# A graph attention layer: first group in halves, last row sums and one remainder in four on VectorE

## The chip, the cores and the metric
One core of one Trainium2 chip. The time is the device time of one execution in microseconds; each kernel is run several times and the median is given. The engines are TensorE (PE, and PEld for its weight loads), VectorE (DVE), ScalarE (ACT), GpSimd (POOL) and SyncE (SP), which here only issues transfers.

## The reference
With N = 4096 nodes and 128 features, x (N x 128, float32) and adj (N x N, int32, zeros and ones, about 0.2% ones, and ones on the diagonal):

```
h   = max(layernorm(x), 0)
Wh  = h @ W;  s1 = Wh @ a1;  s2 = Wh @ a2
e   = leaky_relu(s1[:, None] + s2[None, :], 0.2)
att = softmax(where(adj > 0, e, -9e15), axis=1)
out = x + elu(att @ Wh)
```

## The kernel before
**The idea.** exp(leaky_relu(s1 + s2)) is exp(s1) exp(s2) where s1 + s2 is positive and the same with 0.2 s1 and 0.2 s2 where it is not. So the N x N matrix needs only two masks: entries of adj with a positive sum (mask a) and with a negative sum (mask b). The masks are 8-bit, and TensorE multiplies them by rows Y that hold Wh times exp(s2) (or exp(0.2 s2)), with that factor itself as column 129. Each row is kept as two float16 halves, high and remainder, so one matmul moves 2 x 129 = 258 columns. Wh scaled by the factors is `prod`, float32, in a ring of three groups; the high half is its copy as float16 (ScalarE, `high`, L886), the remainder is `prod` minus that copy.

**Groups, slots, halves.** The 4096 rows are 8 groups of 512, each of four slots of 128 rows. The main stage runs over eight output groups; each has four blocks b of 128 output rows and two halves hf of the 32 source slots, so eight parts r. One part is 16 slots x 2 masks = 32 matmuls (`sum_a` at L1080, `sum_b` at L1084). In output group 0 parts 2 and 3 are split into quarters, and the order of the parts is `FIRST_ORDER`. Group 0 and the first step of group 1 are written out; groups 1 to 6 are a loop, entered after a flag is read, and group 7 is its written-out last.

**VectorE** makes for each part a code of adj (`code_edges`, L441, 128 x 2048), then mask b by AND with the signs (`mask_b`, L449, 128 x 512 as 32-bit words), then mask a by XOR (`mask_a`, L453). It adds up the results of finished blocks (`add_sums`, L629) after ScalarE has scaled mask b's sums (`scale_sums`, L938, which releases `partB_ready`). **ScalarE** makes the signs of s1 + s2 for 512 columns of each of the 32 slots (`signs`, L871).

**The opening stage** works through the eight source groups g: statistics of x, transposition on TensorE (L1034 for groups 0 and 1, L1043 and L1044 for the rest), ReLU copy to `hT` on ScalarE (`store_hT`, L866), projection (`project`, L1064), reading s1 and s2 (`read_s12`, L462), exponentials on ScalarE (`factors`, L881), two small products `fr` (L472), `prod` on VectorE (`scale_rows`, L476), `high` on ScalarE, and the four remainders on GpSimd (L389; for g = 7 in one VectorE operation, L600). The signs of output group 0 are made between these, and VectorE slips in the codes and masks of its first parts. `factors(g)` waits until the ring's buffer is free: until the remainders of group g - 3 are made and its rows summed.

**The row mean.** A row of adj without an edge gets the mean of Wh. So TensorE sums the rows of `prod` times `invf` (one over the factor) over all groups into `p_mean` (`sum_rows`, L1053, four matmuls of 128 columns). The sums of groups 6 and 7 stand inside output group 0, behind parts 0 and 1. VectorE reads the result at L744, ahead of `add_sums(0, 0)`; it also waits there for `e_ready`, for the half sums of part 2 and for `partB_ready`.

**Behind that** VectorE's order is written out: L744, `add_sums(0, 0)`, three small operations, codes and masks of part 5, `add_sums(0, 1)`, codes and masks of part 6, `choose_path` (the flag), four signs of output group 1 (`first_signs(G - 1, 2, 1)`, L489), codes and masks of part 7, `add_sums(0, 2)`, codes of part (1, 0), and its masks with the codes of (1, 1) between them.

Every engine executes its own list in order and waits on semaphores. SyncE's transfers of adj wait for the codes that free a tile (`v_ready`). GpSimd issues the transfer of the s1 row and later the output.

Of the kernel before, what the change touches and what calls it, by code (L numbers as in the profile page):

```python
# [6 lines left out]
def build(nc, x, adj, adjT, W, a1, a2, out):  # L7
    f32, i32 = mybir.dt.float32, mybir.dt.int32
    f16, u8, i8, fp8 = mybir.dt.float16, mybir.dt.uint8, mybir.dt.int8, mybir.dt.float8e4
    ALU = mybir.AluOpType  # L10
# [3 lines left out]
    N, D = x.shape  # L14
# [38 lines left out]

    AHEAD = 4
# [13 lines left out]
    with ctx:  # L68
# [20 lines left out]
        partB = WhM[:, 0:B * 2 * C].rearrange("p (s c) -> p s c", s=B)  # L89
        both = WhM[:, B * 2 * C:2 * B * 2 * C].rearrange("p (s c) -> p s c", s=B)  # L90
        num = WhM[:, 4 * B * C:5 * B * C].rearrange("p (s c) -> p s c", s=B)
        hp = WhM[:, 5 * B * C:5 * B * C + B * D].rearrange("p (s d) -> p s d", s=B)
# [81 lines left out]

        p_mean = PB[0][:, 3 * P:4 * P]
# [24 lines left out]
        h_act_ready = sem("h_act_ready")  # L200
        h_transposed = sem("h_transposed")
# [12 lines left out]
        mean_summed = sem("mean_summed")  # L214
        mean_ready = sem("mean_ready")
# [15 lines left out]
        y_ready = sem("y_ready")  # L231
        minus_ready = sem("minus_ready")
# [114 lines left out]
        def _(pool):  # L347
# [36 lines left out]
            for g in range(G - 1):  # L384
# [25 lines left out]
            with pool.Else():  # L410
                pool.wait_ge(y_ready, S - B)
# [4 lines left out]
        def _(dve):  # L416
# [10 lines left out]
            def normalise_first():  # L427
                dve.wait_ge(rstd_ready, 1)
                for b in range(B):
# [35 lines left out]
            def scale_rows(g):  # L465
# [5 lines left out]
                if g >= ROWS:  # L471
# [5 lines left out]
                                  factor.to_broadcast([P, B, 2, D]), ALU.mult).then_inc(prod_ready, 1)  # L477

# [76 lines left out]
            row_moments(3)  # L555

            for g in range(G):
                scale_rows(g)
                dve.reciprocal(invf[:, g, :], prod[:, g % RING, :, 0, D]).then_inc(inv_ready, 1)

# [12 lines left out]

                if g == 0:
# [24 lines left out]
            dve.wait_ge(y_ready, S - B)  # L599
# [97 lines left out]
            def step(w, r, last, read=True):  # L697
# [5 lines left out]
                if r in (0, 2) and read:  # L703
                    add_sums(w - 1, r // 2 + 2)
# [33 lines left out]
            masks(0, 4)  # L738
            dve.wait_ge(e_ready, 1)

            dve.wait_ge(mean_summed, G)
# [11 lines left out]
            add_sums(0, 1)  # L753
            code_edges(0, 6)
            masks(0, 6)
            choose_path()
            dve.wait_ge(wh_done, G)
            dve.wait_ge(row_done, ROWS)
            first_signs(G - 1, 2, 1)
# [91 lines left out]
        def _(act):  # L851
# [8 lines left out]
            for a in (1, 0):  # L860
                act.activation(warep[:, a, :], ones[:, :], ACT.Copy,
                               scale=Wext[:, D + a:D + a + 1]).then_inc(warep_ready, 1)

# [41 lines left out]
            store_hT(0)  # L905
# [68 lines left out]
            signs(1, 18, S - B - 1)  # L974
            signs(1, S - B - 1, S - B, 1 + B)
# [35 lines left out]
        def _(pe):  # L1011
# [241 lines left out]
```

## Time and profile before

| | us |
|---|---|
| median of 3 runs | 278.36 (277.78 to 278.63) |
| profiled execution, its time | 278.56 |
| profiled execution, its span | 276.9 |
| TensorE busy | 267.5 (97% of the span) |
| VectorE busy | 244.9 (88%) |
| ScalarE busy | 190.3 (69%) |
| GpSimd busy | 44.5 (16%) |

The span is from the first to the last instruction; the time of the same execution holds 1.7 us more. Times in the rows below are microseconds from the start of the span. A busy figure of one engine says how long it worked in a stretch, not that it was what the others waited for.

### The profile page before, as it was taken

Reading aid. Unit: us, or ns where it says so; the run is one execution under the profiler, and the core shown is the slowest. Engines: PE = TensorE matmul, PEld = TensorE weight load, DVE = VectorE, ACT = ScalarE, POOL = GpSimd, SP = SyncE. Lnnn points to the kernel's source line nnn. Section 1 sums busy time; section 2 is a strip of 40 time slices with the busy share of each in tenths; the row PEclk is TensorE's granted clock in tenths of the full one; section 3 lists DMA queues with packets and bytes.
Section 4 is the critical chain, followed back from the end, with each engine's and each line's share of the span. In section 5 each row is a group of like instructions: output and inputs, shape, how many; then the busy total and the mean of one; then the engine's idle time right before and its main releaser. Section 6 shows DMA issues by size and latency. Waiting matters only on the chain.

```text
span 276.9 us, 6655 instructions
## 1 busy us (share of the span) xinstructions
PE 267.5 (97%) x2317; PEld 233.5 (84%) x2317; DVE 244.9 (88%) x498; ACT 190.3 (69%) x331; POOL 44.5 (16%) x68
## 2 busy tenths in 40 slices
PE   7999999999999999999999999999999999999991
PEld 6888988888788888888888888888888888888880
DVE  5799999799999989987999789978997899789973
ACT  2599998679999877777777777777777778001020
POOL 5289992030000100010001000100010000100000
PEclk9999999999999999999999999999999999999997
DMA  7999708079998896887788868888789868100100
GB/s 237 417 436 438 308 0 305 0 289 424 424 336 321 337 367 253 322 343 277 289 305 341 301 272 305 310 331 303 296 310 334 303 246 329 76 2 0 40 25 19
DMA packets 7525, 73.18 MB, mean 264 GB/s; under 512 B 902, under 2 KB 1556, under 8 KB 3028
## 3 DMA queue, kind: packets, MB, share of 16 engines
q1 hardware_dynamic: 6624, 69.47, 65.9%
q0 software_dynamic: 736, 3.42, 3.2%
q8 instruction: 10, 0.16, 0.2%
q10 hardware_dynamic: 148, 0.07, 0.1%
q14 instruction: 7, 0.06, 0.1%
HBM read 70.85 MB, written 2.11 MB: 263 GB/s over the span
## 4 chain that ended last, share of the span: by engine, by line
PE 85%; DVE 8%; ACT 3%; issue 2%; DVEq 0%; POOL 0%; ACTq 0%; POOLq 0%
PE PB L1084 19%; PE PA L1080 19%; PE PR L1084 19%; PE TP L1080 19%; DVE V L441 2%; PE PJ L1015 2%; PE PB L1053 2%; ACT T_mem L871 1%; DVE WhM L476 1%; PE PT L1064 1%; DVE BT L449 1%; PE PJ L1064 1%; DVE WhM L629 1%; PE TP L1044 1%; PE TP L1043 1%
## 5 line engine op out<-in xcount | busy, mean ns | idle before, releaser
L871 ACT ACTIVATE T_mem<-s1row,s (+1 forms) x244 | 153.7, 709 | 1.5 <-issue 1.0
L1080 PE MATMUL PA<-Y,V 128*128 128x258 f16 x512 | 115.4, 272 | 0.7 <-DVE V L453 0.7
L1084 PE MATMUL PB<-Y,BT 128*128 128x258 f16 x512 | 115.4, 273 | 0.0
L1080 PE MATMUL TP<-Y,V 128*128 128x258 f16 x512 | 113.7, 272 | 0.1
L1084 PE MATMUL PR<-Y,BT 128*128 128x258 f16 x512 | 113.6, 273 | 0.0
L441 DVE TENSOR_SCALAR V<-adj_sb 128x2048 uint8<-128x2048 int32 x64 | 78.8, 1231 | 14.2 <-PE PR L1084 9.6
L1080 PEld LDWEIGHTS PA<-Y,V 128*128 128x128 fp8e4 x512 | 50.1, 98 | 8.2 <-issue 0.9
L1080 PEld LDWEIGHTS TP<-Y,V 128*128 128x128 fp8e4 x512 | 50.1, 98 | 7.6 <-issue 0.4
L1084 PEld LDWEIGHTS PB<-Y,BT 128*128 128x128 fp8e4 x512 | 49.5, 97 | 7.5
L1084 PEld LDWEIGHTS PR<-Y,BT 128*128 128x128 fp8e4 x512 | 49.5, 97 | 7.5
L453 DVE TENSOR_TENSOR V<-V,BT 128x512 int32<-128x512 int32 x62 | 43.2, 696 | 0.2
L449 DVE TENSOR_TENSOR BT<-V,T_mem 128x512 int32<-128x512 int32 x62 | 42.8, 691 | 0.3 <-DVE V L441 0.2
L407 POOL DMA_DIRECT2D out<-scratch x7 | 7.6, 1092 | 192.2 <-DVE scratch L663 192.2
L938 ACT ACTIVATE WhM<-PB,E 128x258 f32<-128x258 f32 x16 | 7.6, 475 | 26.9 <-PE PB L1084 26.9
L938 ACT ACTIVATE WhM<-PR,E 128x258 f32<-128x258 f32 x16 | 7.6, 473 | 23.5 <-PE PR L1084 23.5
L389 POOL TENSOR_TENSOR Y<-WhM,Y 128x258 f16<-128x258 f32 x28 | 21.7, 805 | 0.0
L947 ACT ACTIVATE scratch<-scratch 128x128 f32<-128x128 f32 x4 | 1.2, 310 | 15.7 <-DVE scratch L685 15.7
L363 POOL TENSOR_TENSOR rstd<-rstd,minushalf 128x4 f32<-128x4 f32 x8 | 10.0, 1255 | 0.6
L420 DVE BATCH_NORM_STATS2 stats<-x_sb 128x6 f32<-128x128 f32 x32 | 6.9, 277 | 3.4 <-DMA x_sb<-in_x 3.4
L886 ACT ACTIVATE Y<-WhM 128x1032 f16<-128x1032 f32 x8 | 8.5, 1068 | 1.7 <-DVE WhM L476 1.6
L629 DVE SCALAR_TENSOR_TENSOR WhM<-TP,E,WhM 128x258 f32<-128x258 f32 x16 | 7.7, 480 | 2.2 <-PE TP L1080 1.7
L1044 PE MATMUL TP<-negident,mv 128*128 128x128 f32 x48 | 9.3, 275 | 0.0
(117 smaller groups left out, 193.0 us busy)
## 6 DMA issues: line engine op xcount, KB each, us to landing
adj_sb<-in_adjT SPq DMA_DIRECT2D x30, 2048.0 KB, 7.7
adj_sb<-in_adjT SPq DMA_DIRECT2D x4, 1024.0 KB, 9.8
x_sb<-in_x SPq DMA_DIRECT2D x8, 256.0 KB, 4.0
out<-scratch POOLq DMA_DIRECT2D x7, 256.0 KB, 3.2
s1row<-s_rows POOLq DMA_DIRECT2D x1, 1536.0 KB, 10.8
out<-scratch SPq DMA_DIRECT2D x4, 64.0 KB, 2.0
BT<-in_W ACTq DMA_DIRECT2D x1, 64.0 KB, 3.3
BT<-in_a ACTq DMA_DIRECT2D x2, 0.5 KB
```

The source lines that it names most:

```text
L363: pool.tensor_tensor(rstd[:, slots(w)], rstd[:, slots(w)], minushalf[:, slots(w)], ALU.pow).then_inc(rstd_ready, 1)
L389: pool.tensor_tensor(Y[:, g * B + b, :, C:2 * C], prod[:, g % RING, b], Y[:, g * B + b, :, 0:C], ALU.subtract).then_inc(y_ready, 1)
L441: dve.tensor_scalar(V[:, r % R, :], adj_sb[:, b, hf * HC:(hf + 1) * HC], 0.0, float(EDGE), ALU.is_gt, ALU.mult).then_inc(v_ready, 1)
L449: dve.tensor_tensor(half_words(BT, r), half_words(V, r), signs, ALU.bitwise_and).then_inc(bt_ready, 1)
L453: dve.tensor_tensor(half_words(V, r), half_words(V, r), half_words(BT, r), ALU.bitwise_xor).then_inc(at_ready, 1)
L629: dve.scalar_tensor_tensor(both[:, b, :], PA[b % 2][:, 0:2 * C], E[:, 0, bass.ds(w * B + b, 1)], partB[:, b, :], ALU.mult, ALU.add).then_i ...
L871: act.activation(T8[:, (w + 1) % 2, s, :], s1row[:, bass.ds(w * GC, GC)], ACT.Sign, bias=s12[:, s, 1:2]).then_inc(signs_ready, count)
L886: act.activation(y_half(g, 0), prod[:, g % RING], ACT.Copy).then_inc(high_ready, 1)
L938: act.activation(partB[:, b, :], PB[b % 2][:, 0:2 * C], ACT.Copy, scale=E[:, 1, bass.ds(w * B + b, 1)]).then_inc(partB_ready, 1)
L1044: t = nc.tensor.matmul(TP[:, b * P:(b + 1) * P], mv[:, s, 0:1].to_broadcast([P, P]), negident[:, :], start=False, stop=True)
L1080: return nc.tensor.matmul(PA[b % 2][:, 0:2 * C], fp8_slot(V, r, s % HS), Y[:, s, 0, :], start=s == 0, stop=s == S - 1)
L1084: return nc.tensor.matmul(PB[b % 2][:, 0:2 * C], fp8_slot(BT, r, s % HS), Y[:, s, 1, :], start=s == 0 and not beside, stop=s == S - 1)
```

## The change
- The first group's h is normalised, transposed and stored in halves of two slots. TensorE writes the second half into another bank (`p_first`). Its filler matmuls behind the transposition go, and the s2 matmul starts on the first half.
- `spread_s1(0)` (the first s1 row) moves ahead of `project(1)`; its copy by ScalarE and the order of `factors` and `store_hT` move accordingly. The statistics of group 3 move behind the first `scale_rows`.
- `sum_rows(w - 2)` stands in each turn of the opening stage; the sums of groups 6 and 7 leave TensorE. VectorE multiplies those two groups by `invf`, adds them, and adds up the four slots; TensorE sums the result over partitions with one 128-column matmul behind part 6, and VectorE adds that to `meanS`.
- For g from 2 to 6 VectorE makes the fourth slot's remainder (`last_remainder`, 258 elements, behind `read_s12(g + 1)`), and GpSimd three. `pool_slots` counts GpSimd's.
- The four signs of output group 1 that VectorE made go to ScalarE, which makes all 32 (10, 2, 12 and 8 between the `scale_sums`).
- `masks(1, 0)` stands ahead of `code_edges(1, 1)`.
- The buffers `both`, `partB`, `num` and `hp` move within `WhM`, so that groups 6 and 7 stay in the ring for longer.

```
+    SHARED = 2
...
-        partB = WhM[:, 0:B * 2 * C].rearrange("p (s c) -> p s c", s=B)
-        both = WhM[:, B * 2 * C:2 * B * 2 * C].rearrange("p (s c) -> p s c", s=B)
+        both = WhM[:, 4 * B * C:6 * B * C].rearrange("p (s c) -> p s c", s=B)
+        partB = WhM[:, 6 * B * C:8 * B * C].rearrange("p (s c) -> p s c", s=B)
...
+        def pool_slots(groups):
+            return groups * B - max(0, groups - SHARED)
+        def last_rows(k):
+            return prod[:, (G - 2 + k) % RING, :, 0, 0:D]
...
@@ GpSimd
-                for b in range(B):
+                for b in range(B if g < SHARED else B - 1):
...
@@ VectorE
+            def last_remainder(g):
+                dve.wait_ge(high_ready, g + 1)
+                s = g * B + B - 1
+                dve.tensor_tensor(Y[:, s, :, C:2 * C], prod[:, g % RING, B - 1], Y[:, s, :, 0:C],
+                                  ALU.subtract).then_inc(last_y_ready, 1)
...
-            normalise_first()
+            normalise_first((0, 1))
             dve.wait_ge(wa_step, 2)
             dve.tensor_reduce(Wext[:, D:D + 2], wa_prod, AX.X, ALU.add).then_inc(wa_step, 1)
+            normalise_first((2, 3))
...
             read_s12(0)
-            row_moments(3)
             for g in range(G):
                 scale_rows(g)
                 dve.reciprocal(invf[:, g, :], prod[:, g % RING, :, 0, D]).then_inc(inv_ready, 1)
+                if g == 0:
+                    row_moments(3)
...
                 if g + 1 < G:
                     read_s12(g + 1)
+                if SHARED <= g < G - 1:
+                    last_remainder(g)
...
             code_edges(0, 4)
             masks(0, 4)
+            dve.wait_ge(y_ready, S - (G - 1 - SHARED))
+            dve.wait_ge(last_y_ready, G - 1 - SHARED)
+            for k in range(2):
+                dve.wait_ge(prod_ready, G - 1 + k)
+                dve.wait_ge(inv_ready, G - 1 + k)
+                dve.tensor_tensor(last_rows(k), last_rows(k), per_slot(invf[:, G - 2 + k, :], D), ALU.mult).then_inc(rows_step, 1)
             dve.wait_ge(e_ready, 1)
-            dve.wait_ge(mean_summed, G)
+            dve.wait_ge(mean_summed, G - 2)
...
             add_sums(0, 1)
+            dve.wait_ge(rows_step, 2)
+            dve.tensor_tensor(last_rows(0), last_rows(0), last_rows(1), ALU.add).then_inc(rows_step, 1)
+            for k, n in enumerate((2, 1)):
+                dve.wait_ge(rows_step, 3 + k)
+                dve.tensor_tensor(last_rows(0)[:, 0:n, :], last_rows(0)[:, 0:n, :], last_rows(0)[:, n:2 * n, :],
+                                  ALU.add).then_inc(rows_step, 1)
             code_edges(0, 6)
             masks(0, 6)
             choose_path()
-            first_signs(G - 1, 2, 1)
             code_edges(0, 7)
             masks(0, 7)
             add_sums(0, RT)
             code_edges(1, 0)
+            masks(1, 0)
+            code_edges(1, 1)
+            dve.wait_ge(last_mean_summed, 1)
             dve.wait_ge(mean_ready, 1)
-            dve.wait_ge(dve_signs, 2 * DVE_SIGNS + B)
-            step(1, 0, False, False)
+            dve.scalar_tensor_tensor(meanS[:, 0:D], PX[:, 0:D], 1.0 / N, meanS[:, 0:D], ALU.mult,
+                                     ALU.add).then_inc(mean_ready, 1)
...
@@ ScalarE
+            repeat_wa(1)
+            store_first()
+            repeat_wa(0)
             normalise(1)
+            factors(0)
             store_hT(1)
-            factors(0)
+            act.wait_ge(row_done, 1)
+            act.activation(s1row[:, 0:GC], p_row, ACT.Copy).then_inc(row_stored[0], 1)
+            high(0)
             factors(1)
-            high(0)
             store_hT(2)
             high(1)
-            act.wait_ge(row_done, 1)
-            act.activation(s1row[:, 0:GC], p_row, ACT.Copy).then_inc(row_stored[0], 1)
...
-            signs(1, 0, 7)
+            signs(1, 0, 10)
             act.wait_ge(e_ready, 1)
             scale_sums(0, 0, True)
-            signs(1, 7, 9)
+            signs(1, 10, 12)
             scale_sums(0, 1, True)
-            signs(1, 9, 18)
+            signs(1, 12, 24)
             scale_sums(0, RT, True)
+            signs(1, 24, S)
...
@@ TensorE
-            turn_h(0)
-            keep_busy(PJ[:, 0, :], 2)
-            pe.wait_ge(hT_ready, 1)
+            turn_first()
+            pe.wait_ge(first_hT_ready, 1)
             pe.wait_ge(warep_ready, 1)
             nc.tensor.matmul(p_s2, warep[:, 1, :], columns(0, SHIFT_COLS), start=True, stop=True).then_inc(s2_spread, 1)
             project(0)
...
+            turn_h(1)
+            spread_s1(0)
             project(1)
...
             for w in range(ROWS, G):
                 turn_x(w)
+                sum_rows(w - 2)
                 project(w)
...
-                    if first and r == 0:
-                        sum_rows(G - 2)
-                        sum_rows(G - 1)
...
+                    if first and r == R + 2:
+                        pe.wait_ge(rows_step, 5)
+                        pe.wait_ge(mmB_ready, 1)
+                        nc.tensor.matmul(PX[:, 0:D], ones[:, :], last_rows(0)[:, 0, :], start=True,
+                                         stop=True).then_inc(last_mean_summed, 1)
```

## Rows read from the trace of the kernel before

**Rows 1.** The page: busy shares of TensorE; the chain that ended last, by engine.
```profile
PE 267.5 (97%) x2317; PEld 233.5 (84%) x2317; DVE 244.9 (88%) x498; ACT 190.3 (69%) x331; POOL 44.5 (16%) x68
...
PE 85%; DVE 8%; ACT 3%; issue 2%; DVEq 0%; POOL 0%; ACTq 0%; POOLq 0%
```

**Rows 2.** The view of stretches: busy us and (instructions) by engine, granted clock, DMA.
```profile
core 0: us, PE busy (x) PEld busy (x) DVE busy (x) ACT busy (x) POOL busy (x), PEclk, DMA share, GB/s
...
53.54:70.27 16.73, 15.96 (x140) 13.32 (x139) 16.13 (x31) 14.41 (x25) 2.98 (x2) 1.00 0.81 323
70.27:270.71 200.44, 200.40 (x1792) 174.20 (x1792) 180.34 (x314) 135.38 (x230) 7.64 (x7) 1.00 0.71 264
```

**Rows 3.** The timeline of TensorE: start us, duration us, line, tiles, [idle ahead].
```profile
38.15 0.27 PE L1080 MATMUL PA<-Y,V 128*128 128x258 f16 x1
...
41.73 1.05 PE L1053 MATMUL PB<-WhM,invf 128*128 128x128 f32 x8
42.62 0.27 PE L1080 MATMUL TP<-Y,V 128*128 128x258 f16 x1
...
58.13 0.38 PE L1162 MATMUL PT<-mmD,ones 2*128 2x2 f32 x2
58.44 0.28 PE L1080 MATMUL PA<-Y,V 128*128 128x258 f16 x1
...
65.88 0.27 PE L1080 MATMUL TP<-Y,V 128*128 128x258 f16 x1
...
70.27 0.27 PE L1080 MATMUL PA<-Y,V 128*128 128x258 f16 x1 [0.66 <-DVE V L453]
```

**Rows 4.** The timeline of VectorE, 51 to 70 us.
```profile
51.28 0.69 DVE L453 TENSOR_TENSOR V<-V,BT 128x512 int32<-128x512 int32 x1
53.54 0.29 DVE L744 TENSOR_SCALAR meanS<-PB 128x128 f32<-128x128 f32 x1 [1.57 <-ACT WhM L938]
...
59.73 0.69 DVE L453 TENSOR_TENSOR V<-V,BT 128x512 int32<-128x512 int32 x1
...
61.47 1.68 DVE L489 TENSOR_SCALAR T_mem<-s1row,stats 128x512 int8<-128x512 f32 x4
...
68.07 1.22 DVE L441 TENSOR_SCALAR V<-adj_sb 128x2048 uint8<-128x2048 int32 x1
69.21 0.68 DVE L453 TENSOR_TENSOR V<-V,BT 128x512 int32<-128x512 int32 x1
```

**Rows 5.** The timeline of ScalarE, 42 to 53 us.
```profile
42.75 1.08 ACT L886 ACTIVATE Y<-WhM 128x1032 f16<-128x1032 f32 x1 [1.61 <-DVE WhM L476]
...
46.28 4.38 ACT L871 ACTIVATE T_mem<-s1row,s 128x512 int8<-128x512 f32 x7
52.93 0.48 ACT L938 ACTIVATE WhM<-PB,E 128x258 f32<-128x258 f32 x1 [2.27 <-PE PB L1084]
```

**Rows 6.** The timeline of VectorE, 10 to 51 us.
```profile
10.36 0.42 DVE L550 TENSOR_REDUCE shift<-PR 128x1 f32<-128x256 f32 x1 [0.94 <-PE PR L1091]
...
12.84 1.23 DVE L476 TENSOR_TENSOR WhM<-PT,WhM 128x1024 f32<-128x1024 f32 x1 [0.49 <-ACT WhM L881]
...
26.39 0.64 DVE L472 TENSOR_TENSOR fr<-WhM,rstd 128x8 f32<-128x8 f32 x1
...
31.59 0.13 DVE L472 TENSOR_TENSOR fr<-WhM,rstd 128x8 f32<-128x8 f32 x1
...
37.13 1.11 DVE L449 TENSOR_TENSOR BT<-V,T_mem 128x512 int32<-128x512 int32 x1
38.28 1.04 DVE L453 TENSOR_TENSOR V<-V,BT 128x512 int32<-128x512 int32 x1
...
41.49 1.23 DVE L476 TENSOR_TENSOR WhM<-PJ,fr 128x1024 f32<-128x1024 f32 x1
...
46.57 1.23 DVE L600 TENSOR_TENSOR Y<-WhM,Y 128x1032 f16<-128x1032 f32 x1
...
50.55 0.69 DVE L449 TENSOR_TENSOR BT<-V,T_mem 128x512 int32<-128x512 int32 x1
```

**Rows 7.** The timeline of GpSimd, 33 to 43 us.
```profile
33.50 9.78 POOL L389 TENSOR_TENSOR Y<-WhM,Y 128x258 f16<-128x258 f32 x12
```

More of the change, by code:

```diff
@@ L425, in row_stats, with normalise_first @@
                     dve.bn_aggr(mv[:, s, 0:2], stats[:, s, :]).then_inc(mv_done, 1)
-            def normalise_first():
+            def normalise_first(slots):
                 dve.wait_ge(rstd_ready, 1)
-                for b in range(B):
+                for b in slots:
                     dve.tensor_scalar(h_sb[:, 0, b, :], x_sb[:, b, :], mv[:, b, 0:1], rstd[:, b:b + 1],
@@ L695, in finish_end, with step @@
                                          ALU.add).then_inc(last_res_ready, 1)
-            def step(w, r, last, read=True):
+            def step(w, r, last):
                 mask_b(w, r)
@@ L701, in step @@
                 mask_a(w, r)
-                if r in (0, 2) and read:
+                if r in (0, 2):
                     add_sums(w - 1, r // 2 + 2)
@@ L859, in _, with repeat_wa, store_first @@
             act.wait_ge(wa_step, 3)
-            for a in (1, 0):
+            def repeat_wa(a):
                 act.activation(warep[:, a, :], ones[:, :], ACT.Copy,
                                scale=Wext[:, D + a:D + a + 1]).then_inc(warep_ready, 1)
+            def store_first():
+                act.wait_ge(first_turned, 1)
+                act.activation(hT[:, 0:B // 2, :], TP[:, 0:GC // 2].rearrange("p (s q) -> p s q", s=B // 2),
+                               ACT.Relu).then_inc(first_hT_ready, 1)
+                act.wait_ge(h_transposed, 1)
+                act.activation(hT[:, B // 2:B, :], p_first.rearrange("p (s q) -> p s q", s=B // 2),
+                               ACT.Relu).then_inc(hT_ready, 1)
             def store_hT(w):
@@ L1025, in _, with turn_first @@
             pe.wait_ge(ident_ready, 1)
-            def turn_h(w):
-                if w:
-                    pe.wait_ge(h_act_ready, w * B)
-                    pe.wait_ge(hT_ready, w)
-                else:
-                    pe.wait_ge(h_ready, B)
+            def turn_first():
+                pe.wait_ge(h_ready, B // 2)
+                for b in range(B // 2):
+                    t = nc.tensor.transpose(TP[:, b * P:(b + 1) * P], h_sb[:, 0, b, :], ident[:, :])
+                t.then_inc(first_turned, 1)
+                pe.wait_ge(h_ready, B)
+                for b in range(B // 2):
+                    t = nc.tensor.transpose(p_first[:, b * P:(b + 1) * P], h_sb[:, 0, B // 2 + b, :], ident[:, :])
+                t.then_inc(h_transposed, 1)
+            def turn_h(w):
+                pe.wait_ge(h_act_ready, w * B)
+                pe.wait_ge(hT_ready, w)
+                pe.wait_ge(first_hT_ready, 1)
                 for b in range(B):
@@ L1097, in _ @@
             nc.tensor.matmul(PB0[:, :], zero.to_broadcast([1, P]), zero.to_broadcast([1, 512]), start=True, stop=False)
+            turn_h(1)
+            spread_s1(0)
             project(1)
             pe.wait_ge(negident_step, 2)
-            SUMMED = {3: (0,), 4: (1,), 5: (2,), 6: (3, 4), 7: (5,)}
             for w in range(ROWS, G):
                 turn_x(w)
-                if w == ROWS:
-                    spread_s1(0)
-                for g in SUMMED.get(w, ()):
-                    sum_rows(g)
+                sum_rows(w - 2)
                 project(w)
@@ L1115, in wait_for_half @@
                 if isinstance(w, int) and w == 0 and r < R:
-                    pe.wait_ge(y_ready, (hf + 1) * HS)
+                    pe.wait_ge(y_ready, pool_slots((hf + 1) * G // H) if hf == 0 else S - (G - 1 - SHARED))
+                    pe.wait_ge(last_y_ready, G // H - SHARED if hf == 0 else G - 1 - SHARED)
                     for k in range(ROWS):
```

30 lines of the change are left out of this document (17 added, 13 removed).

## The prediction
> **What bounds the kernel now.** The first thing to read is the page's shares [rows 1]: TensorE is busy 97% of the span and is 85% of the chain that ended last. That is an average over two stages. The stretches [rows 2] part them. From 70.27 to 270.71 us TensorE runs 1792 matmuls without a gap that counts (200.40 of 200.44 us), at a granted clock of 1.00, the 2.4 GHz level. The change touches nothing there, so that stretch and the 6.2 us behind it move as one block. The question is only when the first matmul of group 1 starts, now 70.27 [rows 3]; I call it F.
>
> Ahead of F, from 53.54 to 70.27, TensorE is busy 15.96 of 16.73 us and VectorE 16.13. TensorE pauses twice: the last half of group 0 starts at 65.88, right behind its masks, and F waits 0.66 us for VectorE's L453, which ends at 69.21 + 0.68 = 69.89 [rows 3, 4]. VectorE in turn was never idle from 53.54 on, and ahead of that it idled 1.57 us (51.97 to 53.54), waiting for ScalarE's L938 [rows 4, 5]. So F is set by VectorE: by the moment at which it begins L744 (53.54), and by what stands behind it. TensorE's own work counts only as a floor.
>
> **Part 1, row sums taken off TensorE.** Two sum_rows in group 0 (L1053) go. Each holds TensorE from 41.73 to 42.62 at the first, 0.89 us, together 1.78 us [rows 3]. One 128-column matmul comes in. The nearest row is L1162, two tiny matmuls that make a gap of 0.41 between 58.03 and 58.44; I take 0.3, bounds 0.1 and 0.6. One half is 32 matmuls: 38.15 to 41.73, 3.58 us. The floor for F is then the stream's start + 8 x 3.58 + 0.22 (two transposes) + 0.41 + 0.3 = start + 29.6. With today's start, 38.15, that is 67.7. It is not reached, because VectorE is later than that.
>
> **Part 2, VectorE's work behind the masks.** VectorE now does this:
> - Two products of 512 elements (last rows times invf) ahead of L744. A 512-element operation with both inputs in SBUF takes 0.69 us alone (L449 at 50.55) and the next starts 0.60 to 0.73 behind it [rows 6]; independent ones cost 0.60, so 1.20 together. They fall into the idle 1.57 us, which covers them if nothing else is late.
> - Three sums of 512, 256 and 128 elements ahead of code_edges(0, 6), each waiting for the one before. The 1032-element L600 takes 1.23 [rows 6], so an element costs (1.23 - 0.69)/520 = 1.04 ns; 256 take 0.42 and 128 take 0.29. With 0.03 for each dependence and 0.09 of overlap at the end: 0.72 + 0.45 + 0.20 = 1.37 us. Nothing hides them.
> - first_signs(7, 2, 1) goes: four signs at 61.47, 1.60 us of VectorE's time. masks(1, 0) now stands ahead of code_edges(1, 1), the 1.14 us L441 at 68.07 [rows 4].
> The masks of part 6 end today at 59.73 + 0.69 = 60.42. New, they end at 60.42 + 1.37 + s, s being the shift of L744. Behind them VectorE needs 69.89 - 60.42 = 9.47, less 1.60 and 1.14, 6.7 us, for the masks of (1, 0). TensorE needs 0.15 (part 7 today starts that much behind its masks) + 3.58 + 0.3 + 3.58 = 7.6 us from the same point. TensorE is now the longer of the two: the signs and the reordering give back no more than the wait at 65.88 and at F, and F = 60.42 + 1.37 + 7.6 + s = 69.4 + s. Entering group 1's loop may leave a gap of its own there (today 0.38 us lie between the end of L453 and F, against 0.15 at part 7), so 0 to 0.25 on top; I take none.
> ScalarE gets four signs more. One costs (4.38 - 0.10)/7 = 0.61 [rows 5], 2.44 together. ScalarE idles 2.27 and 1.58 us for TensorE in this stretch, the first shown in [rows 5], and these cover them. But three of the signs moved ahead of scale_sums(0, 0), which L744 waits for.
>
> **Part 3, one remainder of four on VectorE (groups 2 to 6).** This sets s. Let u be the shift of the last scale_rows (L476 at 41.49, [rows 6]). ScalarE's L886 follows it (42.75), 7 signs began at 46.28; ten end 10 x 0.61 later, at 52.4 + u, L938 takes 0.48, and L744 starts 0.13 behind: 53.0 + u. On VectorE alone, L744 could start at 51.88 + 1.20 + (u less 0.4) = 52.7 + u. ScalarE's chain is later, so s = u - 0.54.
> What makes up u:
> - Start: the first group in halves lets the s2 matmul begin on half of hT, about 0.6 us sooner, and four row statistics (0.78) go behind the first scale_rows (L476, 12.84). VectorE idles 0.94 us ahead of L550 [rows 6] and 0.85 more ahead of 12.84. The s1row copy also leaves ScalarE's busy stretch. I get 0.3 to 0.55 sooner at the third group: -0.4.
> - Five remainders of 258 elements: 0.69 - 254 x 1.04 ns = 0.43 alone, 0.34 each in a row: +1.7.
> - Waits. L449 at 37.13 takes 1.11 against 0.69 at 50.55, L453 at 38.28 1.04, and the tiny L472 0.64 at 26.39 against 0.13 at 31.59 [rows 6]; the long ones all fall while GpSimd makes remainders (twelve in a row from 33.50, 9.78 us, 0.81 each, [rows 7]). Over eleven such operations from 26.39 to 42.72 the excess is 3.6 us, 0.33 each. The new operation has both inputs in SBUF too. Four of the five meet a busy GpSimd: +1.3. Bounds: 0, and five whole GpSimd remainders of 0.65, 3.25.
> - Relief: GpSimd has five remainders fewer, about 4 us, so it falls idle between groups 5 and 6; the two masks at 37.13 and 38.28 lose their 0.77 of excess. A quarter of the other 2.4 us goes: 0.6. Idle of 0.15 and 0.12 us around 25 us is used up: 0.3. Together -1.7; bounds -0.3 and -2.5.
> u = -0.4 + 1.7 + 1.3 - 1.7 = 0.9, and s = 0.4.
>
> The Trainium skill, SBUF: State Buffer, "Who interferes with whom", has a rule that speaks against this part: a VectorE instruction with two SBUF inputs and a GpSimd instruction that reads SBUF exclude each other for a whole instruction, so work shared between the two isn't done side by side. The excess at 37.13 and 38.28 and its absence at 50.55 [rows 6] agree with it. If the new operations never met such a lock (and only the idle were given back), u would be -0.4 + 1.7 - 0.3 = 1.0 against 0.9: waits and relief offset each other, and the rule moves the range more than the sum.
>
> **The sum.** F = 69.4 + 0.4 = 69.8 against 70.27: 0.5 us sooner. The profiled execution's span becomes 276.4, its time 278.1 from 278.56. The median shown, 278.36, is 0.2 below that execution; 278.36 - 0.5 gives 277.9. The start of TensorE's stream does not enter: it moves to about 39.1 (ScalarE's hT of group 7 comes later with u), and the stall ahead of part 6 takes that up: 39.1 + 6 x 3.58 + 0.63 = 61.2, against masks at 62.2.
>
> **The rivals.**
> Cover wins (0.33). GpSimd, with fewer remainders, leaves VectorE free and most of the new operations find no collision: waits 0.5, relief 1.9, u = -0.4 + 1.7 + 0.5 - 1.9 = -0.1, s = -0.6 (ScalarE allows 52.9, VectorE 52.6). F = 68.8, 1.5 us sooner, 276.9. For it: 31.59 shows an operation among remainders without any excess. Against: GpSimd works almost without a pause from 20 to 43 us, and is behind by whole groups from 33.50.
> The shared stretch costs more (0.20): slower. The place is the remainder behind read_s12(g + 1), where GpSimd has just got the same group's work; each of VectorE's waits a whole GpSimd remainder, 0.65, the delayed factors delay ScalarE, and relief stays at 0.8. u = -0.4 + 1.7 + 3.25 - 0.8 = 3.7 less what ScalarE's slack takes, some 1.3: 2.4, s = 1.9, F = 71.3, 279.4. It decides for slower beyond u = 2.2. Against: on average 0.33 was waited, not 0.65.
> The change doesn't bring what it says (0.05): the moved signs make ScalarE late for masks(1, 1), and F and the half behind it wait. ScalarE would end its signs at 62.6 + 8 x 0.61 = 67.5, ahead of VectorE, so this is improbable; price 0.5 us, back to 278.4.
> My forecast (0.42): the parts nearly cancel, 0.0 to 0.8 us sooner.
>
> **How the numbers follow.** About 0.3% (0.84 us) is what a measurement of this kernel can tell from no change. The forecast's own range, from its u of 0.5 to 1.5, is 277.4 to 278.5. Faster by over 0.3% is the first rival and the near edge of the forecast, 0.36; slower by over 0.3% is the second and an edge, 0.21; the rest 0.43. The range reaches from 276.6 (the first rival with u down to -0.4) to 279.2, which leaves the outer halves of the second rival and a little of the first outside.
>
> **What would show it.** L744 at 53.9 (53.54 + s); masks of part 6 ending near 62.2, with TensorE waiting about 1 us ahead of it; no wait for VectorE ahead of F and F near 69.8; the new remainders at 0.43 to 1.1 us; L449 and L453 of part 1 back at 0.69. If the last scale_rows starts before 41.5, u was too high and the first rival holds; if after 43.7, the second. Should TensorE not wait ahead of part 6, its own work was the bound, and the row sums taken off it were worth what they took.

## The result and the profile after

The changed kernel takes 280.55 us (median of 4 runs, 280.27 to 280.87) against 278.41 (4 runs). The ratio is 1.0084, with a 95% interval of 1.0069 to 1.0099: slower by 2.1 us, where 0.5 us faster was forecast. The profiled execution took 280.27 us, 1.7 more than the one before (278.56); its span is 278.6.

From the page of the kernel after, busy shares and the engines' shares of the chain that ended last (against [rows 1]):

```profile
PE 265.0 (95%) x2299; PEld 230.5 (83%) x2299; DVE 249.1 (89%) x505; ACT 192.8 (69%) x336; POOL 41.5 (15%) x63
...
PE 75%; DVE 14%; issue 5%; ACT 4%; DVEq 1%; POOL 0%; POOLq 0%
```

TensorE worked 2.5 us less and the kernel lasted longer; the chain lies 10 points less on TensorE and 6 more on VectorE.

The view of stretches of the kernel after, cut at L778 (the old L744), at the start of part (1, 0), at the start of part (1, 1), and at the end of the stream (against [rows 2]):

```profile
core 0: us, PE busy (x) PEld busy (x) DVE busy (x) ACT busy (x) POOL busy (x), PEclk, DMA share, GB/s
55.60:71.39 15.79, 15.01 (x132) 12.87 (x133) 15.27 (x29) 14.06 (x24) 1.95 (x2) 1.00 0.80 314
71.39:75.92 4.53, 3.74 (x34) 3.04 (x32) 3.00 (x6) 4.32 (x8) 0.00 (x0) 1.00 1.00 394
75.92:272.79 196.87, 196.82 (x1760) 171.09 (x1760) 178.09 (x312) 131.80 (x225) 7.64 (x7) 1.00 0.71 262
```

The long stretch has again no gap that counts. All of the loss lies ahead of it: it ends 2.08 us later than before (272.79 against 270.71). What stands behind it, the last sums and the output, took 5.8 us here and 6.2 before, so the span grew by 1.7 only; in the other runs that end takes 5.9 to 6.2, with no order in it. The timeline of TensorE, kernel after (L1140 is the old L1080; against [rows 3]):

```profile
39.87 0.27 PE L1140 MATMUL PA<-Y,V 128*128 128x258 f16 x1
...
56.38 0.27 PE L1140 MATMUL PA<-Y,V 128*128 128x258 f16 x1 [1.76 <-issue]
...
60.36 0.28 PE L1140 MATMUL PA<-Y,V 128*128 128x258 f16 x1
...
64.02 0.27 PE L1140 MATMUL TP<-Y,V 128*128 128x258 f16 x1
...
67.59 0.38 PE L1221 MATMUL PT<-WhM,ones 128*128 128x128 f32 x2
67.81 0.27 PE L1140 MATMUL TP<-Y,V 128*128 128x258 f16 x1
...
71.39 0.27 PE L1140 MATMUL PA<-Y,V 128*128 128x258 f16 x1
...
75.92 0.27 PE L1140 MATMUL PA<-Y,V 128*128 128x258 f16 x1 [0.79 <-DVE V L470]
```

The first row is the stream's start, then parts 4, 5 and 6, the new matmul of the row sums, part 7, (1, 0) and (1, 1). F, the start of (1, 0), went from 70.27 to 71.39, 1.12 us. There is no wait at F itself; but there is a new one ahead of (1, 1), 74.97 to 75.92, 0.95 us. Together 2.07 us, the shift of the stream's end within 0.01.

The timeline of VectorE, kernel after (L493 is scale_rows, L499 the new remainders, L772 the two products, L778 the first meanS, L805 the second; against [rows 4] and [rows 6]):

```profile
11.07 1.23 DVE L493 TENSOR_TENSOR WhM<-PT,WhM 128x1024 f32<-128x1024 f32 x1 [0.65 <-ACT WhM L932]
...
21.46 0.80 DVE L499 TENSOR_TENSOR Y<-WhM,Y 128x258 f16<-128x258 f32 x1
...
25.87 0.81 DVE L499 TENSOR_TENSOR Y<-WhM,Y 128x258 f16<-128x258 f32 x1
...
32.00 0.41 DVE L499 TENSOR_TENSOR Y<-WhM,Y 128x258 f16<-128x258 f32 x1
...
36.52 0.80 DVE L499 TENSOR_TENSOR Y<-WhM,Y 128x258 f16<-128x258 f32 x1
...
41.12 0.81 DVE L499 TENSOR_TENSOR Y<-WhM,Y 128x258 f16<-128x258 f32 x1
...
44.10 1.22 DVE L493 TENSOR_TENSOR WhM<-PJ,fr 128x1024 f32<-128x1024 f32 x1
...
54.05 1.29 DVE L772 TENSOR_TENSOR WhM<-WhM,invf 128x512 f32<-128x512 f32 x2
55.60 0.29 DVE L778 TENSOR_SCALAR meanS<-PB 128x128 f32<-128x128 f32 x1 [0.26 <-ACT WhM L991]
...
63.18 0.69 DVE L470 TENSOR_TENSOR V<-V,BT 128x512 int32<-128x512 int32 x1
...
70.39 1.22 DVE L458 TENSOR_SCALAR V<-adj_sb 128x2048 uint8<-128x2048 int32 x1
71.53 0.28 DVE L805 SCALAR_TENSOR_TENSOR meanS<-PT,meanS 128x128 f32<-128x128 f32 x1
73.34 0.69 DVE L466 TENSOR_TENSOR BT<-V,T_mem 128x512 int32<-128x512 int32 x1 [1.53 <-ACT T_mem L921]
```

The last scale_rows starts at 44.10 instead of 41.49: u = 2.61. The five remainders take 0.80, 0.81, 0.41, 0.80 and 0.81. L778 starts at 55.60 instead of 53.54: s = 2.06. The masks of part 6 end at 63.18 + 0.69 = 63.87. Behind the second meanS operation VectorE idles 1.53 us, which it never did there before.

ScalarE in the same stretch (L937 is `high`, L991 the scaling; against [rows 5]):

```profile
45.35 1.08 ACT L937 ACTIVATE Y<-WhM 128x1032 f16<-128x1032 f32 x1 [2.31 <-DVE WhM L493]
...
48.88 6.22 ACT L921 ACTIVATE T_mem<-s1row,s 128x512 int8<-128x512 f32 x10
55.01 0.46 ACT L991 ACTIVATE WhM<-PB,E 128x258 f32<-128x258 f32 x1
```

Ten signs follow the late L937 without a pause, and L991 stands right behind them, no longer waiting for TensorE as at 52.93 in [rows 5].

And the chain of waits of the kernel after, 71.6 to 72.7 us; DVEq is VectorE's sequencer, which reads the flag and branches:

```profile
71.62 0.21 DVE meanS L805
71.83 0.03 issue
71.85 0.55 DVEq L810
72.41 0.04 issue
72.44 0.22 DVEq L810
72.66 0.03 issue
72.69 0.04 DVEq L810
```

The view of waits names ScalarE's L921 as releaser of the mask at 73.34, but ScalarE's 32nd sign had ended at 69.66. The chain shows the real reason: reading the flag (L810) begins only when the meanS operation has ended, because a wait for it stands ahead. In the kernel before, the same chain has the reading (L769) at 68.79 to 69.25, while the code that began at 68.07 was still running.

### The profile page after: what moved, and what is told of

Same layout as the page of the kernel before. It is cut to its first block, busy times and chain, and to the rows that moved or that the text cites. A ratio compares the mean times of both kernels' runs of the same rounds, so it can differ in the third digit from the quotient of the medians.

```text
span 278.6 us, 6631 instructions
## 1 busy us (share of the span) xinstructions
PE 265.0 (95%) x2299; PEld 230.5 (83%) x2299; DVE 249.1 (89%) x505; ACT 192.8 (69%) x336; POOL 41.5 (15%) x63
## 4 chain that ended last, share of the span: by engine, by line
PE 75%; DVE 14%; issue 5%; ACT 4%; DVEq 1%; POOL 0%; POOLq 0%
PE PR L1144 18%; PE TP L1140 18%; PE PB L1144 17%; PE PA L1140 17%; DVE V L458 4%; ACT T_mem L921 3%; PE PJ L1066 2%; DVE BT L466 1%; DVE stats L437 1%; DVE Y L499 1%; DVE V L470 1%; DVE T_mem L512 1%; DVE fr L489 1%; DVE WhM L656 1%; ACT scratch L943 1%
## 5 line engine op out<-in xcount | busy, mean ns | idle before, releaser
L921 ACT ACTIVATE T_mem<-s1row,s (+1 forms) x248 | 156.2, 709 | 2.7 <-issue 2.3
L1140 PE MATMUL PA<-Y,V 128*128 128x258 f16 x512 | 115.4, 272 | 2.6 <-issue 1.8
L1140 PE MATMUL TP<-Y,V 128*128 128x258 f16 x512 | 113.7, 272 | 0.0
L458 DVE TENSOR_SCALAR V<-adj_sb 128x2048 uint8<-128x2048 int32 x64 | 79.2, 1238 | 13.4 <-PE PR L1144 9.2
L1140 PEld LDWEIGHTS PA<-Y,V 128*128 128x128 fp8e4 x512 | 50.1, 98 | 10.5 <-issue 3.2
L1140 PEld LDWEIGHTS TP<-Y,V 128*128 128x128 fp8e4 x512 | 50.1, 98 | 7.4 <-issue 0.2
L991 ACT ACTIVATE WhM<-PR,E 128x258 f32<-128x258 f32 x16 | 7.5, 471 | 23.5 <-PE PR L1144 23.5
L991 ACT ACTIVATE WhM<-PB,E 128x258 f32<-128x258 f32 x16 | 7.6, 472 | 23.1 <-PE PB L1144 23.1
L406 POOL TENSOR_TENSOR Y<-WhM,Y 128x258 f16<-128x258 f32 x23 | 20.5, 922 | 1.2 <-ACT Y L937 1.2
L937 ACT ACTIVATE Y<-WhM 128x1032 f16<-128x1032 f32 x8 | 8.6, 1074 | 3.5 <-DVE WhM L493 3.5
L1103 PE MATMUL TP<-ident,x_sb 128*128 128x128 f32 x48 | 9.3, 275 | 0.0
## 6 DMA issues: line engine op xcount, KB each, us to landing
s1row<-s_rows POOLq DMA_DIRECT2D x1, 1536.0 KB, 10.8
```

Source lines behind the costliest of these rows:

```text
L458: dve.tensor_scalar(V[:, r % R, :], adj_sb[:, b, hf * HC:(hf + 1) * HC], 0.0, float(EDGE), ALU.is_gt, ALU.mult).then_inc(v_ready, 1)
L921: act.activation(T8[:, (w + 1) % 2, s, :], s1row[:, bass.ds(w * GC, GC)], ACT.Sign, bias=s12[:, s, 1:2]).then_inc(signs_ready, count)
L991: act.activation(partB[:, b, :], PB[b % 2][:, 0:2 * C], ACT.Copy, scale=E[:, 1, bass.ds(w * B + b, 1)]).then_inc(partB_ready, 1)
L1103: nc.tensor.matmul(TP[:, b * P:(b + 1) * P], x_sb[:, s, :], ident[:, :], start=True, stop=False)
L1140: return nc.tensor.matmul(PA[b % 2][:, 0:2 * C], fp8_slot(V, r, s % HS), Y[:, s, 0, :], start=s == 0, stop=s == S - 1)
```

## The experiments

Theory A: VectorE is late, by the five remainders, and the late L778 sets F. Theory B: the remainders are covered, and the row sums moved to VectorE, with the wait behind them, are the cost.

**1. All remainders on GpSimd.** In the changed kernel:

```
-    SHARED = 2
+    SHARED = 7
```

> The changed kernel, but GpSimd again makes all four remainders of every group. Theory A (VectorE is late because of the five remainders: they occupy it 3.25 us, and the last scale_rows starts 2.6 us later than before): the last scale_rows starts near 41.3 instead of 44.10, meanS (L778) near 53.0 instead of 55.60, part (1, 0) near 68.9 instead of 71.39, with a wait of 0.8 us left ahead of part (1, 1): 277.8. Theory B (the row sums on VectorE and the wait ahead of the branch are what costs, and the remainders are covered by idle time on the way): part (1, 0) moves by under 1 us, time 279.5 or more.

Measured: 278.76 us (ratio 1.0028, 1.0017 to 1.0038), 1.8 us less than the changed kernel (1.6 by the two ratios, as the kernel before took 278.18 beside this run and 278.41 beside the changed one). L777 (meanS) at 54.13, part (1, 0) 3.58 us behind 66.34, at 69.92, and 0.96 us lost ahead of (1, 1). So the direction is A's, but the size is not: the last scale_rows stands at 42.53, not at 41.3. Timeline of VectorE, experiment 1 (L489 is the old L472, L458 the old L441, L512 the old L489):

```profile
14.59 1.23 DVE L493 TENSOR_TENSOR WhM<-PJ,WhM 128x1024 f32<-128x1024 f32 x1
...
18.39 0.52 DVE L489 TENSOR_TENSOR fr<-WhM,rstd 128x8 f32<-128x8 f32 x1
...
20.18 1.67 DVE L458 TENSOR_SCALAR V<-adj_sb 128x2048 uint8<-128x2048 int32 x1
...
28.68 2.91 DVE L512 TENSOR_SCALAR T_mem<-s1row,stats 128x512 int8<-128x512 f32 x4
...
42.53 1.22 DVE L493 TENSOR_TENSOR WhM<-PJ,fr 128x1024 f32<-128x1024 f32 x1
```

Without any remainder of its own in groups 2 to 6 VectorE is still 1.04 us later than before at the last scale_rows, although the second one, at 14.59, was sooner than before (14.89). Between these two it lost 1.34 us. The excess is in three operations: L489 0.52 against 0.13 us, the code at 20.18 1.67 against 1.20, the four signs 2.91 against 2.08; together 1.69, of which other places gave some back.

**2. The late wait.** In the changed kernel the wait for the corrected meanS goes into the group's sum_parts:

```
-            dve.wait_ge(mean_ready, 2)
...
+                dve.wait_ge(mean_ready, 2)
```

> The changed kernel, but VectorE's wait for the corrected meanS stands inside the group's sum_parts and no longer ahead of the reading of the flag. Theory A (the wait empties VectorE's queue, so that 1.5 us of reading the flag, branching and entering the loop lie bare, and TensorE waits 0.95 us ahead of part (1, 1)): VectorE's gap between the meanS operation and mask b of (1, 1) falls from 1.53 to under 0.6, TensorE has no wait there, 279.6. Rival (the signs on ScalarE, which the view names as releaser, or the transfers are what it waited for): the gap stays, 280.5.

Measured: 279.94 us (1.0067, 1.0053 to 1.0081), 0.6 less, but the interval overlaps that of the changed kernel; the trace decides. VectorE begins mask b of (1, 1) 0.42 us behind the start of the meanS operation (72.20, 72.62), and TensorE has no wait there. Timeline of VectorE, experiment 2 (L806 the second meanS operation):

```profile
72.20 0.28 DVE L806 SCALAR_TENSOR_TENSOR meanS<-PT,meanS 128x128 f32<-128x128 f32 x1
72.62 0.69 DVE L466 TENSOR_TENSOR BT<-V,T_mem 128x512 int32<-128x512 int32 x1
```

The edit leaves the signs and the transfers as they are, and the gap went, so the rival falls. From the start of the first meanS operation to the start of the last 16 matmuls it is 214.27 us here and 215.22 in the changed kernel, 0.95 less.

**3. Both.**

> Both edits: all remainders on GpSimd and the late wait. Theory A: the gains add, part (1, 0) near 68.9 and no wait behind it: 277.0, below the kernel before by 1.4. Theory B, or a third bound that appears: not below 278.0.

Measured: 277.80 us (0.9988, 0.9979 to 0.9997). The two gains add (278.76 - 277.80 = 0.96 from the late wait, the size of the gap), but 277.0 was missed by the same 0.8 us as in experiment 1: meanS at 53.98, part (1, 0) at 69.77.

**4. The remainders alone,** on the kernel before.

```
-                for b in range(B):
+                for b in range(B if g < SHARED else B - 1):
...
+                if SHARED <= g < G - 1:
+                    last_remainder(g)
```

> The kernel before with one edit: VectorE makes the fourth remainder of groups 2 to 6. Theory A: the last scale_rows starts 2.5 to 3.0 later than 41.49, TensorE's stream about 1.9 later, and L744 with it: 280.2. Theory B: within 0.5 of the kernel before.

Measured: 279.49 us (1.0051, 1.0036 to 1.0066), 1.3 slower. The last scale_rows at 43.55 (+2.06), TensorE's stream at 39.31 (+1.16), meanS at 54.71 (+1.17). So the remainders are not covered, and that half of theory B is out; A holds, with both terms expected too large. B's other half, the wait, is true (0.96 us in experiment 3), and its row sums turn out to be no cost (experiment 11).

**5. GpSimd writes and reads nothing.** In the changed kernel, groups 2 to 6 (GpSimd's three remainders of each of these groups are left out of the result):

```
-                        pool.tensor_tensor(Y[...], prod[...], Y[...], ALU.subtract)
+                        pool.memset(Y[:, g * B + b, :, C:2 * C], 0.0)
```

> The changed kernel, but in groups 2 to 6 GpSimd sets its three remainders to zero instead of making them, so that it writes and reads nothing (this leaves the remainders of 15 slots out of the result). Theory A1 (VectorE's new remainders take 0.80 instead of 0.43 us because GpSimd reads at the same time): the five take 0.41 to 0.45 each, the masks of parts 0 and 1 0.69, and the last scale_rows starts 2 to 3 us ahead of 44.10. Rival (0.80 is the operation's own price with a strided float16 result): four of them stay near 0.80.

Measured in one run: timeline of VectorE, L502 the remainder, L496 scale_rows:

```profile
21.51 0.80 DVE L502 TENSOR_TENSOR Y<-WhM,Y 128x258 f16<-128x258 f32 x1
...
26.33 0.41 DVE L502 TENSOR_TENSOR Y<-WhM,Y 128x258 f16<-128x258 f32 x1
...
41.35 1.22 DVE L496 TENSOR_TENSOR WhM<-PJ,fr 128x1024 f32<-128x1024 f32 x1
```

The first remainder, made while GpSimd still worked on group 1's real ones, takes 0.80; the other four 0.41, 0.41, 0.42 and 0.43. The last scale_rows stands 2.75 us sooner. So 0.8 is not the operation's price: half of it is waiting for GpSimd. Three of the four short ones ran beside GpSimd's zeros. In the changed kernel the one short remainder (32.00, 0.41) is the one that fell into an idle stretch of GpSimd, 31.32 to 33.55. This run also shows what the changed kernel does with an early VectorE: meanS starts at 52.84 and part (1, 0) at 68.64.

**6. The signs and the order alone,** on the kernel before.

```
-            first_signs(G - 1, 2, 1)
...
-            step(1, 0, False, False)
+            masks(1, 0)
+            code_edges(1, 1)
...
-            signs(1, 0, 7)
+            signs(1, 0, 10)
```

> The kernel before with two edits only: ScalarE makes all 32 signs of output group 1 (10, 2, 12, 8), and masks(1, 0) stands ahead of code_edges(1, 1). Theory (these are the parts of the change that take work off VectorE's chain, 1.60 + 1.14 us, until TensorE itself is the bound: 38.15 + 8 x 3.58 + 1.78 + 0.22 + 0.41 = 69.2): part (1, 0) at 69.2 to 69.4 instead of 70.27, no wait ahead of part 7 or (1, 0): 277.3. Rival (ScalarE becomes late for part (1, 1), or the flag's reading lies bare here too): 278.2 or more.

Measured: 278.63 us (1.0017, 0.9992 to 1.0043), no change that can be told, and a spread (277.86 to 281.35, and one run of 282.5 beyond) that the other kernels don't have. The expected 277.3 was missed, and the time is the rival's. F is where it was expected: TensorE runs from 58.68 without a gap, so part (1, 0) starts at 69.42. The gain is lost behind it. ScalarE's timeline, then TensorE's:

```profile
72.18 5.00 ACT L868 ACTIVATE T_mem<-s1row,s  x8 [4.20 <-DVE BT L449]
77.09 0.46 ACT L935 ACTIVATE WhM<-PR,E 128x258 f32<-128x258 f32 x1
```

```profile
78.34 0.27 PE L1076 MATMUL TP<-Y,V 128*128 128x258 f16 x1 [1.60 <-DVE WhM L629]
```

ScalarE stood 4.20 us, until the s1 row, sent by GpSimd at 57.73, had landed, 13.2 us later by the page, where 10.8 was the time before. The row names VectorE's L449 as releaser; the chain of waits goes through the transfer, 57.73 to 70.92, and then through the steps of ScalarE's sequencer to the first sign at 72.18. VectorE had freed the tiles of adj sooner, so their transfers shared more of that time; that this made it late is the likely reason and not shown by itself. L935, behind eight signs, then released TensorE 1.6 us late.

**7. The opening in halves alone,** on the kernel before (turn_first, store_first, normalise_first in two calls, the moved statistics, s1 row and ScalarE's order).

> The kernel before with the first group in halves only (with the moved statistics, s1 row, and ScalarE's order). With all remainders on GpSimd the last scale_rows stood at 42.53 in e1_pool_all, 1.04 later than before. Theory C (the sooner start changes which of VectorE's instructions meet GpSimd's remainders, and on balance more do): the first scale_rows near 11.6, the last at 42.3 to 42.7, time 278.6 to 279.2. Rival D (it is the row sums' place in the turns of the opening stage): the last scale_rows at 41.0 to 41.5, time 277.6 to 278.3.

Measured: 279.17 us (1.0027, 1.0005 to 1.0049). The last scale_rows at 42.80: theory C, not D.

**8. The old opening,** in the kernel of experiment 3.

> The kernel of e3_both with the opening of the kernel before (first group whole, filler matmuls, statistics and s1 row where they were); the row sums of groups 6 and 7 stay on VectorE. Theory C: the last scale_rows near 41.5 instead of 42.4, meanS near 53.1, part (1, 0) at 69.0: 277.1. Rival D: it stays near 42.4, 277.8.

Measured: 277.65 us (0.9971, 0.9957 to 0.9985). Timeline of VectorE:

```profile
18.23 0.17 DVE L479 TENSOR_TENSOR s<-PT,rstd 128x8 f32<-128x8 f32 x1 [0.55 <-PE PT L1122]
...
42.24 1.23 DVE L493 TENSOR_TENSOR WhM<-PJ,fr 128x1024 f32<-128x1024 f32 x1
```

The three operations are back at 0.13, 1.20 and 2.09, but the last scale_rows stands at 42.24: s12 of group 2 came 0.55 us late, because `sum_rows(0)` now stood ahead of its projection on TensorE. By its time this run is rival D's (277.8), not C's (277.1). So D is true as well: the new place of the row sums costs 0.7 us where the opening is whole (experiment 11), and nothing where it is in halves (from the second scale_rows to the last 27.93 us in experiment 7, 27.94 in experiment 1).

**9 and 10. The two openings without GpSimd's reads.** In the kernel before and in that of experiment 7, for groups 0 to 6 (their remainders are left out of the result):

```
-                    pool.tensor_tensor(Y[...], prod[...], Y[...], ALU.subtract)
+                    pool.memset(Y[:, g * B + b, :, C:2 * C], 0.0)
```

> The kernel before, but GpSimd sets all 28 of its remainders to zero instead of making them, so it reads nothing there (this leaves the remainders of groups 0 to 6 out of the result). It is the pair of e10_halves_writes_only. Theory C (meetings with GpSimd's reads cost VectorE time): L472, the masks and the signs lose their excess of about 3 us, and the last scale_rows starts at 38.5 to 40 instead of 41.49.

> The same edit on the opening in halves (e7_opening): the remainders of groups 0 to 6 left out. With GpSimd's reads the opening in halves ended 1.31 us later than the whole one (42.80 against 41.49), although it started 1.0 sooner. Theory C: without the reads that turns round, and the last scale_rows stands 0.2 to 0.8 AHEAD of that of e9_whole_writes_only. Rival E (the new order itself is longer, on ScalarE or TensorE): it stays 0.5 or more behind.

Measured in one run each. VectorE's timeline of the whole opening (L475 scale_rows, L440 codes), then of the one in halves (L478, L443):

```profile
14.49 1.21 DVE L475 TENSOR_TENSOR WhM<-PJ,WhM 128x1024 f32<-128x1024 f32 x1
...
19.99 1.64 DVE L440 TENSOR_SCALAR V<-adj_sb 128x2048 uint8<-128x2048 int32 x1
...
40.04 1.22 DVE L475 TENSOR_TENSOR WhM<-PJ,fr 128x1024 f32<-128x1024 f32 x1
```

```profile
14.78 1.22 DVE L478 TENSOR_TENSOR WhM<-PJ,WhM 128x1024 f32<-128x1024 f32 x1
...
20.16 2.15 DVE L443 TENSOR_SCALAR V<-adj_sb 128x2048 uint8<-128x2048 int32 x1
...
40.73 1.22 DVE L478 TENSOR_TENSOR WhM<-PJ,fr 128x1024 f32<-128x1024 f32 x1
```

From the second scale_rows to the last it is 25.55 us whole and 25.95 in halves, 0.40 apart. With GpSimd's reads it was 26.60 (14.89 to 41.49) and 27.93 (14.87 to 42.80), 1.33 apart. So 0.93 of the loss goes when GpSimd makes no remainders, as C says. The edit takes away their reads and also most of their length (four take 1.07 us where nothing meets them, against 2.5 to 3.5 before), and these two runs don't part the one from the other. Of the 0.40 that stays, the code at 20.16 alone has 0.51 more, and it met GpSimd's writes. What C got wrong is the sign: the halves did not come out ahead. Their last scale_rows is 0.69 us behind, which meets the condition of rival E (0.5 or more), though 0.29 of it was there at the second scale_rows (14.78 against 14.49), more than the order explains, as executions differ by that much there (see below). The 0.66 us gained at the first is spent on the statistics that moved behind it.

Experiment 9 shows one thing more. It took 278.63 us, nothing gained, although its last scale_rows was 1.45 sooner; VectorE then idled 3.61 us ahead of meanS. In the kernel before, L744 waits for TensorE's part 2 and so for the stream's start, 38.15 or, here, 38.30. So in that kernel being sooner in the opening brings nothing, and being later counts in part (experiment 4: 2.06 us at the last scale_rows, 1.17 at meanS). In the changed kernel, whose TensorE is through its parts sooner without the row sums, it does bring something (experiment 5).

**11. The old turns too.** Experiment 8 with the row sums of groups 0 to 5 at their old places.

```
-                sum_rows(w - 2)
+                for g in SUMMED.get(w, ()):
+                    sum_rows(g)
```

> e8_old_opening with the row sums of groups 0 to 5 at their old places too, so that the change is left with: sums of groups 6 and 7 on VectorE, all signs on ScalarE, masks(1, 0) first, the late wait. In e8 s12 of group 2 waited 0.55 for TensorE behind sum_rows(0). Theory: that wait goes, the last scale_rows starts at 41.5 instead of 42.24, meanS at 53.1, part 4 at 53.9, part (1, 0) 15.0 behind it at 68.9: 277.0. Rival: another bound (the s1 row's return, or VectorE) keeps it at 277.5 or more.

Measured: 276.97 us (0.9959, 0.9946 to 0.9973). The last scale_rows at 41.53, meanS at 53.13, part 4 at 53.91, and part (1, 0) 3.58 behind 65.34, at 68.92. All steps as expected. So moving the last row sums to VectorE costs nothing by itself.

**12. The s1 row sooner.** Experiment 6 with L747, L748 and L750 put into VectorE's idle 1.57 us.

```
             masks(0, 4)
+            dve.wait_ge(turned, 1)
+            dve.tensor_copy(s1T[:, :], PX[0:S - ROWS * B, P:2 * P]).then_inc(s1T_ready, 1)
...
             dve.wait_ge(e_ready, 1)
```

> e6_signs_order with VectorE's copy of s1 and its two small operations put into the 1.57 us in which it idles ahead of L744. In e6 ScalarE stood still until 72.18 for the s1 row, and TensorE lost 1.6 us ahead of part (1, 2); single runs lay between 277.86 and 282.5. Theory F (the s1 row's transfer, issued by GpSimd behind that copy, races with the tiles of adj): issued 2 us sooner it lands by 69.5, TensorE has no wait there, the runs come together, and TensorE alone is the bound, part (1, 0) at 69.3: 277.2. Rival: the transfer lands late whenever VectorE frees tiles sooner, and the spread stays.

Measured: 276.81 us (0.9951, 0.9937 to 0.9965), five runs from 276.57 to 276.83. Timeline of VectorE:

```profile
51.55 0.27 DVE L740 COPY s1T<-PT 24x128 f32<-24x128 f32 x1
...
53.22 0.29 DVE L749 TENSOR_SCALAR meanS<-PB 128x128 f32<-128x128 f32 x1 [0.94 <-ACT WhM L935]
```

The copy stands at 51.55, the row's transfer leaves at 54.26 instead of 57.73, ScalarE passes from the 32nd sign into group 2 without a pause, and TensorE runs from part 0 of the stream (37.83) to the end without a wait for anyone: part (1, 0) at 68.85 = 37.83 + 8 x 3.58 + 1.78 + 0.22 + 0.41, to 0.03. That floor is now the bound. The row sums stay on TensorE, and with them on VectorE (experiment 11) it took about the same, 276.97.

## Why the prediction was wrong

The direction was wrong; the likeliest case lost to the second rival, "the shared stretch costs more", whose condition, u beyond 2.2, was met (2.61). Its F of 71.3 is near the measured 71.39, but by luck: each of its remainders was to wait 0.65 us and relief was to stay at 0.8, where four waited about 0.4, one nothing, and relief was 1.3; and it had the opening still 0.4 sooner. It had no wait behind F either.

- **The place** was right in the main: nothing moves behind the start of part (1, 1), and the late L744 sets F. But the prediction had nothing between F and part (1, 1), and there 0.95 was lost. (VectorE was not "never idle" behind 53.54: it stood 0.20 us ahead of the mask at 67.46, which changes no step.)
- **From u to F** the working held. s = u - 0.54 gives 2.07; measured 2.06. Masks of part 6: 60.42 + 1.37 + 2.06 = 63.85; measured 63.87. F = 69.4 + s = 71.45; measured 71.39. The new matmul cost 0.22 (67.59 to 67.81; 0.3 taken), the sums 1.39 (59.81 to 61.20; 1.37 taken).
- **The remainders** were sized nearly right: 1.7 + 1.3 = 3.0 for the five, measured 3.25 from start to next start (0.73, 0.73, 0.34, 0.72, 0.73). Four of five met a busy GpSimd, as assumed. Their net effect on the last scale_rows, between experiment 1 and the changed kernel, is 1.93 (29.87 against 27.94 us from the second scale_rows on), so relief was 1.3 of the 1.7 forecast. Net that is 1.93 against 1.3, a miss of 0.6. The relief that was named came: the two masks at 39.73 and 40.43 took 0.66 and 0.69. The Trainium skill, SBUF — State Buffer, "Who interferes with whom", says that a VectorE instruction with two SBUF inputs contends with a GpSimd instruction that reads SBUF, not with one that only writes; experiment 5 agrees, 0.80 beside real remainders against 0.41 to 0.43 beside GpSimd's zeros.
- **The step that failed in the working of u is "Start: -0.4".** It took the opening in halves as a shift that all later steps inherit. It gained 0.66 us at the second scale_rows of this execution (14.23 against 14.89; in experiment 7 only 0.02) and then lost 1.34, which I had not in the sum at all: the new order changes which of VectorE's instructions meet GpSimd. The term came out as +0.68, a miss of 1.08. Part of the 0.66 is chance: in the seven kernels with the halves the second scale_rows starts at 14.23 to 14.89, 14.58 in the mean, in the seven with the old opening at 14.49 to 15.13, 14.80 in the mean, though VectorE's work up to there is the same within each seven. The first scale_rows is 1.2 us sooner in the mean, and the moved statistics spend most of it. Among kernels with GpSimd's real remainders, the code and L489 are longer in every one with the halves, and in none with the old opening; the signs too, and these also where only the remainders moved (2.75 in experiment 4). I had counted relief in this term and no new meetings.
- **The step that failed behind F** is the sentence that entering the loop may leave 0 to 0.25 us. I looked at TensorE. VectorE reads the flag too, and in the kernel before its sequencer did that while a 1.22 us code was running. The change put `wait_ge(mean_ready, 2)` ahead of it, so 1.5 us of reading and branching lay bare, and TensorE lost 0.95. I had not asked what is queued behind this added wait.
- **A wait named at the wrong place:** the stall ahead of part 6 stands in truth ahead of part 4 (1.76 us at 56.38), which needs the bank that add_sums(0, 0) reads out. The row names no releaser; that it is this one follows from the program and from the distance: in experiments 1, 3, 8 and 11 as well part 4 starts 0.78 behind the first meanS operation. And from there it is 15.0 us to F by TensorE's work. Both paths give the same F here, within 0.1 us, which is why the sum still came out; that is luck.

The account of the 2.07 us: u = -0.66 + 1.34 + 1.93 = 2.61, s = 2.06, less 0.94 that the change gave back in all between L744 and F (16.73 us before, 15.79 after), so F 1.12 later; 0.95 behind it. Of the 2.65 us between forecast and measurement F has 1.59 (71.39 against 69.8), nearly all of it from u, which was 1.7 too small, and the wait 0.95; the remaining 0.1 lies in the spread of executions.

Curiously experiment 3, which had u = 0.88 and no wait, took 277.80, what was forecast for the whole change; that is chance.

## What to carry to other kernels

A sooner start is worth something only where the engine that bounds the stage receives it; between engines that wait for each other, as VectorE and GpSimd did here, a change of phase can reshuffle the meetings, so count new ones as well as those that go, and read the same operation's duration in both traces. Ahead of a branch, look at what each engine's sequencer must wait for: here reading the flag was free while a long instruction of the same engine ran, and cost 0.95 us of TensorE's time when it did not. Fill an engine's idle stretch with its own work from behind the bound (experiment 12) before moving work between engines; and taking work off the busiest engine (1.78 us of row sums) brings nothing while another one feeds it late (experiment 11 against 12: 276.97 and 276.81).

## What the runs showed of the hardware

- The meetings of VectorE and GpSimd repeat to 0.02 us from execution to execution: from the second scale_rows to the last it is 26.59 to 26.61 us in four kernels with the old opening and turns (before, 6, 11, 12), 27.93 to 27.94 in three with the halves (1, 3, 7), and 29.87 and 29.89 in two with the remainders too (after, 2). They are a property of the order, not noise. When the second scale_rows starts is not: it differs by up to 0.66 us between executions whose VectorE did the same up to there.
- VectorE's code operation (tensor_scalar, int32 to uint8) met GpSimd's memsets too: 1.64 to 2.15 us in experiments 9 and 10 against 1.22 with GpSimd idle (49.30 in the kernel before), while the small two-input L472 stayed at 0.12 to 0.17 there. Where the code had begun first (38.58 in experiment 9) it kept its 1.22, and GpSimd's four memsets took 1.93 us instead of 1.07.
- VectorE's flag reading and entry into the loop take 1.5 us when nothing covers them (71.81 to 73.34), against a gap of 0.14 us where it runs behind a 1.22 us code (experiment 2).
- A 1.5 MB transfer issued by GpSimd took 10.5 to 13.2 us to land beside SyncE's tiles, and the kernel's time followed it once it was the last to come.
